# First attention of a two-layer model: denominators as a ones column of the values, the expert choice a batch earlier, a new TensorE order, semaphores in place of drains

### What is the reference?

```python
x = x + _L0_xattn_ref(_layernorm(x), ctx_512, Wq, Wkv, Wo)      # 16 heads, head size 8
x = x + _L0_ffn_ref(_layernorm(x), Wr, br, W1, b1, W2, b2)      # 8 experts, one a token
x = x + _L1_xattn_ref(_layernorm(x), ctx_512, ...)
x = x + _L1_ffn_ref(_layernorm(x), ...)

def _L0_xattn_ref(x, z, Wq, Wkv, Wo):
    Q = (x @ Wq.T).reshape(B, xN, 16, 8)
    K, V = (z @ Wkv.T).reshape(B, zN, 2, 16, 8)[:, :, 0], ...[:, :, 1]
    attn = softmax(einsum('bqhd,bkhd->bhqk', Q, K) * 8 ** -0.5, axis=-1)
    return einsum('bhqk,bkhd->bqhd', attn, V).reshape(B, xN, 128) @ Wo.T

def _L0_ffn_ref(x, Wr, br, W1, b1, W2, b2):
    expert_idx = argmax(x @ Wr.T + br, axis=-1)
    ...                                                          # two linear layers of that expert
```

### Which lines change?

1. A head's value block is 32 columns of which 8 held values and 24 zeros; the ninth is now set to ones, once, at the start. The product of weights and values so gives the denominator too, and the 16 denominator matmuls go. The four head groups now accumulate two and two into two column blocks of 128 in place of four into one, so the outputs, the transposes around the reciprocals and the scaling are 256 columns wide in place of 128, and the output projection is two accumulated matmuls in place of one. Its weights, twice as wide with rows of zeros, move to another place in SBUF.
2. The chain transpose, reciprocal, transpose, scaling on VectorE waits for the values; before, all but the scaling waited for the denominator matmuls alone.
3. The expert choice (largest logit, its index, mask) works on t3 in place of t4; the router's logits and counts move on TensorE from the end of a step to places ahead of the score columns, and the transpose for the router goes ahead of the projections.
4. In VectorE's step drains between dependent instructions become semaphore waits, and the instructions of different batches are interleaved.
5. ScalarE copies the router's transposed rows ahead of the queries, and GpSimd issues the two scatters at the end of its step in place of ahead of the second norm.

Cut to its core (left out: tile and semaphore declarations, the host's weight layout, bodies of `top_a`, `index_a`, `mask_a`, `positions_a`, `counts_a`, `weighted_a`, which are the instructions of `choose_a` and `dest_a` one by one, each with a semaphore):

```diff
+VSLOT, VGROUP = 544, 144
...
-        v_all = sb("vS", [P, 1024 + 32])
+        v_all = sb("vS", [P, VSLOT + 4 * VGROUP])
...
# TensorE
-            def denominators_a(t):
-
-                pe.wait_ge(s_aexp, t.n(2, 2))
-                for g in range(NG):
-                    for j in range(4):
-                        last = mm(dbank[32 * j:32 * j + 32, 0:P], dimcol[0:CTX, g, :],
-                                  weights_a(t, g)[:, j * P:(j + 1) * P], start=(g == 0), stop=(g == 3))
-                last.then_inc(s_aden, 1)
-
             def values_a(t):
                 pe.wait_ge(s_v, t.n(1, 1))
                 for g in range(NG):
                     for j in range(4):
-                        last = mm(obank[32 * j:32 * j + 32, 0:P],
-                                  vS[0:CTX, t.slot, (4 * g + j) * 32:(4 * g + j + 1) * 32],
-                                  weights_a(t, g)[:, j * P:(j + 1) * P], start=(g == 0), stop=(g == 3))
+                        at_v = VSLOT * t.slot + VGROUP * g - 16 * (g % 2) + 32 * j
+                        last = mm(obank[32 * j:32 * j + 32, g // 2 * P:g // 2 * P + P],
+                                  v_all[0:CTX, at_v:at_v + 32],
+                                  weights_a(t, g)[:, j * P:(j + 1) * P], start=(g % 2 == 0), stop=(g % 2 == 1))
                 last.then_inc(s_aval, 1)
...
             def half_a(at):
...
                     score_rows_a(u)
                 if h:
                     pe.wait_ge(s_zT, h.n(1, 1))
+                if t3:
+                    pe.wait_ge(s_xn, t3.n(1, 1))
+                    tr(m0[:, 256:384], xnR[:, t3.batch % 4, :], ident).then_inc(s_xnt, 1)
+                if h:
                     if u:
                         pe.wait_ge(s_v, u.n(1, 1))
                     mm(m1[:, 0:P], wqT0[:, :], zT[:, :], start=True, stop=True)
                     mm(m1[:, P:P + CTX], wkvT0[:, 0:P], cT[:, :], start=True, stop=True)
                     mm(m1[0:CTX, 256:384], cT[:, :], wkvT0[:, P:2 * P], start=True, stop=True)\
                         .then_inc(s_qps, 1)
-                if t3:
-                    pe.wait_ge(s_xn, t3.n(1, 1))
-                    tr(m0[:, 256:384], xnR[:, t3.batch % 4, :], ident).then_inc(s_xnt, 1)
                 if t4:
                     pe.wait_ge(s_lg, t4.n(1, 1))
                 if t5:
                     pe.wait_ge(s_cumr, t5.n(1, 1))
-                if t:
-                    denominators_a(t)
+                if t3:
+                    router_logits(t3, dbank, wrT0, E0)
                 if u:
                     pe.wait_ge(s_anm, u.n(1, 1))
                     if t2:
...
                     pe.wait_ge(s_oT, t2.n(1, 1))
                     if t3:
                         pe.wait_ge(s_xnT, t3.n(1, 1))
-                    mm(m0[:, 0:P], oT[:, t2.slot, 0:P], woT0[:, :], start=True, stop=True)\
+                    mm(m0[:, 0:P], oT[:, t2.slot, 0:P], woT0[:, 0:P], start=True, stop=False)
+                    mm(m0[:, 0:P], oT[:, t2.slot, P:2 * P], woT0[:, P:2 * P], start=False, stop=True)\
                         .then_inc(s_li1, 1)
+                if t4:
+                    router_counts(t4, dbank[:, P:2 * P], E0)
                 if u:
                     score_columns_a(u)
                 if t:
                     values_a(t)
-                if t and (t3 or t4):
-                    pe.wait_ge(s_adenT, t.n(1, 1))
-                if t3:
-                    pe.wait_ge(s_xnT, t3.n(1, 1))
-                    router_logits(t3, dbank, wrT0, E0)
-                if t4:
-                    router_counts(t4, dbank[:, P:2 * P], E0)
...
# ScalarE
+                if t3:
+                    act.wait_ge(s_xnt, t3.n(1, 1))
+                    af(xnT[:, :], m0[:, 256:384], ACT.Copy).then_inc(s_xnT, 1)
+                if h:
                     act.wait_ge(s_qps, h.n(1, 1))
...
-                if t3:
-                    act.wait_ge(s_xnt, t3.n(1, 1))
-                    af(xnT[:, :], m0[:, 256:384], ACT.Copy).then_inc(s_xnT, 1)
...
# GpSimd
-                if t5:
-                    if t5.off == 0 and isinstance(t5.i, int):
-                        pool.wait_ge(s_init, 16 * NINIT)
-                    pool.wait_ge(s_dest, t5.n(1, 1))
-                    pool.nop(nofuse=True)
-                    g_.indirect_dma_start(out=list0_d, out_offset=bass.IndirectOffsetOnAxis(
-                        ap=dest[:, t5.bs, 0:1], axis=0), in_=tokid[:, t5.bs:t5.bs + 1],
-                        in_offset=None).then_inc(s_sc[t5.bs], 16)
-                    g_.indirect_dma_start(out=xs_d, out_offset=bass.IndirectOffsetOnAxis(
-                        ap=dest[:, t5.bs, 0:1], axis=0), in_=xnR[:, t5.batch % 4, :],
-                        in_offset=None).then_inc(s_sc[t5.bs], 16)
...
+                if t5:
+                    if t5.off == 0 and isinstance(t5.i, int):
+                        pool.wait_ge(s_init, 16 * NINIT)
+                    pool.wait_ge(s_dest, t5.n(1, 1))
+                    pool.nop(nofuse=True)
+                    g_.indirect_dma_start(out=list0_d, out_offset=bass.IndirectOffsetOnAxis(
+                        ap=dest[:, t5.bs, 0:1], axis=0), in_=tokid[:, t5.bs:t5.bs + 1],
+                        in_offset=None).then_inc(s_sc[t5.bs], 16)
+                    g_.indirect_dma_start(out=xs_d, out_offset=bass.IndirectOffsetOnAxis(
+                        ap=dest[:, t5.bs, 0:1], axis=0), in_=xnR[:, t5.batch % 4, :],
+                        in_offset=None).then_inc(s_sc[t5.bs], 16)
...
# VectorE
+            dve.wait_ge(s_made, 2)
+            for s in range(2):
+                v_.memset(v_all[:, VSLOT * s:VSLOT * s + 4 * VGROUP].rearrange("p (g w) -> p g w", g=NG)[:, :, 0:P]
+                          .rearrange("p g (j c) -> p g j c", j=4)[:, :, :, D0:D0 + 1], 1.0)
...
+            def tokens_a(v):
+
+                s = v.bs
                 if positive(n := v.pair(32)):
                     dve.wait_ge(s_sc[s], n)
                 v_.tensor_scalar(tokid[:, s:s + 1], tokid[:, s:s + 1], 2.0 * P, None, ALU.add)
-                after()
-                v_.tensor_reduce(dest[:, s, 0:1], posw[:, 0:E0], AX.X, ALU.max).then_inc(s_dest, 1)
+
...
+            def denominators_a(t):
+
+                dve.wait_ge(s_aval, t.n(1, 1))
+                v_.transpose(out=denT[:, 0:2 * P], in_=obank[:, 0:2 * P]).then_inc(s_arec, 1)
+
             def reciprocals_a(t):
-                dve.wait_ge(s_aden, t.n(1, 1))
-                v_.transpose(out=denT[:, 0:P], in_=dbank[:, 0:P]).then_inc(s_adenT, 1)
-                after()
-                v_.reciprocal(rd[:, :].rearrange("p (b g) -> p b g", b=4),
-                              denT[:, 0:P].rearrange("p (b g x) -> p b g x", b=4, g=NG)[:, :, :, 0])
-                after()
-                v_.transpose(out=rS[:, 0:P].rearrange("p (h x) -> p h x", x=D0),
-                             in_=rd[:, :].unsqueeze(2).to_broadcast([P, HEADS, D0]))
+                dve.wait_ge(s_arec, t.n(3, 1))
+                v_.reciprocal(rd[:, :], denT[:, 0:2 * P].rearrange("p (m x) -> p m x", x=2 * D0)[:, :, D0])\
+                    .then_inc(s_arec, 1)
+
+            def spread_a(t):
+
+                dve.wait_ge(s_arec, t.n(3, 2))
+                v_.transpose(out=rS[:, 0:2 * P].rearrange("p (h x) -> p h x", x=2 * D0),
+                             in_=rd[:, :].unsqueeze(2).to_broadcast([P, HEADS, 2 * D0])).then_inc(s_arec, 1)
+
+            def attended_a(t):
+
+                dve.wait_ge(s_arec, t.n(3, 3))
+                v_.tensor_tensor(oT[:, t.slot, 0:2 * P], obank[:, 0:2 * P], rS[:, 0:2 * P], ALU.mult)\
+                    .then_inc(s_oT, 1)
             def half_a(at):
                 u, t, t2, t3, t4, h2 = at(0), at(-1), at(-2), at(-3), at(-4), at(2)
                 if u:
                     maxima_a(u)
                 if h2:
-                    norm_stats(st_h, xres[:, h2.batch, :], s_hvar)
+                    v_.bn_stats(st_h[:, 0:6], xres[:, h2.batch, :]).then_inc(s_hst, 1)
                 if u:
                     add_maxima_a(u)
-                if t:
-                    reciprocals_a(t)
+                if h2:
+                    dve.wait_ge(s_hst, h2.n(1, 1))
+                    v_.bn_aggr(st_h[:, 6:8], st_h[:, 0:6]).then_inc(s_hvar, 1)
+                if t2:
+                    dve.wait_ge(s_li1, t2.n(1, 1))
+                    v_.tensor_tensor(xres[:, t2.batch, :], xres[:, t2.batch, :], m0[:, 0:P], ALU.add)\
+                        .then_inc(s_res, 1)
+                if t4:
+                    dve.wait_ge(s_cum, t4.n(1, 1))
+                if t3:
+                    dve.wait_ge(s_lgps, t3.n(1, 1))
+                    v_.tensor_tensor(lg[:, 0:E0], dbank[:, 0:E0], br0[:, :], ALU.add).then_inc(s_lg, 1)
+                if t4:
+                    positions_a(t4)
+                if t2:
+                    if t3:
+                        dve.wait_ge(s_xn, t3.n(1, 1))
+                    dve.wait_ge(s_res, t2.n(1, 1))
```

(87 more changed lines are left out.)

### Where does the old version spend its time?

One profiled execution on the slowest core, in us unless ns is written; L12 is line 12 of the kernel. 1 busy time (PEld: TensorE's weight loads), 2 busy tenths in 40 slices (PEclk: granted clock), 3 DMA queues, 4 the chain that ended last, 5 costly groups with the idle time before them and its releaser, 6 DMA issues. The chain is left out here.

```text
span 2463.6 us, 92470 instructions
## 1 busy us (share of the span) xinstructions
PE 2215.4 (90%) x34600; PEld 1834.5 (74%) x34600; DVE 1767.3 (72%) x6038; ACT 1633.3 (66%) x3410; POOL 1538.9 (62%) x2510
## 2 busy tenths in 40 slices
PE   6999899985986999999999999999999999985555
PEld 4777677764885788888888888888888888873433
DVE  4777678764673677777778777777787778764568
ACT  4556556642553688888888888888888888873210
POOL 1545455552453567777777777777777777764556
PEclk9999999997997999999999999999999999995975
DMA  7243623212220011100000000000000000000248
GB/s 151 70 87 75 64 72 80 54 28 53 62 56 9 5 33 64 49 13 12 8 10 8 8 7 6 8 7 7 6 7 6 7 5 7 4 3 18 70 146 240
DMA packets 147879, 99.91 MB, mean 41 GB/s; under 512 B 47690, under 2 KB 129646, under 8 KB 147054
## 3 DMA queue, kind: packets, MB, share of 16 engines
q1 hardware_dynamic: 130798, 78.24, 13.6%
q0 software_dynamic: 16640, 15.76, 2.2%
HBM read 51.59 MB, written 56.80 MB: 44 GB/s over the span
## 5 line engine op out<-in xcount | busy, mean ns | idle before, releaser
L1739 DVE TENSOR_REDUCE rdx<-core 128x16 f32<-128x1920 f32 (+1 forms) x128 | 284.7, 2224 | 154.3 <-PE core L811 154.0
L1274 POOL DMA_INDIRECT xs_d<-xpay,dest x256 | 268.2, 1048 | 187.3 <-DVE st_x L1643 106.0
L1113 ACT ACTIVATE kbd<-core 128x1024 f32<-128x1024 f32 (+1 forms) x256 | 245.8, 1011 | 8.2 <-PE core L850 8.2
L811 PEld LDWEIGHTS core<-pTm,qT 32*128 32x128 f32 x4096 | 125.8, 186 | 98.1 <-ACT qT L1117 94.3
L845 PE MATMUL core<-qT,pTm 32*128 32x128 f32 (+1 forms) x4096 | 194.6, 306 | 0.4 <-ACT nm3T L1099 0.4
L1176 POOL TENSOR_SCALAR st_h<-st_h 128x1 f32<-128x1 f32 x192 | 45.3, 236 | 220.2 <-DVE st_h L1373 163.9
L845 PEld LDWEIGHTS core<-qT,pTm 32*128 32x128 f32 (+1 forms) x4096 | 162.0, 186 | 19.3 <-issue 10.9
L1130 ACT ACT_TABLE_LOAD x128 | 164.2, 1283 | 2.3
L1108 ACT ACT_TABLE_LOAD x124 | 159.1, 1283 | 2.2
L1428 DVE TENSOR_REDUCE rdx<-core 128x8 f32<-128x960 f32 x128 | 142.2, 1152 | 23.2 <-PE core L646 22.7
L797 PE MATMUL bank<-zT,wq 128*128 128x128 f32 x1024 | 150.0, 290 | 0.5 <-DVE oT L1666 0.5
(11 more groups left out here) (247 smaller groups left out, 6954.1 us busy)
## 6 DMA issues: line engine op xcount, KB each, us to landing
c_d<-zeros SPq DMA_DIRECT2D x64, 256.0 KB
big<-c_d SPq DMA_DIRECT2D x64, 256.0 KB
big<-in_w SPq DMA_DIRECT2D x3, 2048.0 KB, 8.5
qT<-xs_d SPq DMA_DIRECT2D x72, 64.0 KB
vS<-xs_d SPq DMA_DIRECT2D x64, 65.0 KB, 1.9
xs_d<-zeros SPq DMA_DIRECT2D x8, 512.0 KB
yb<-y_d SPq DMA_DIRECT2D x64, 64.0 KB
xs_d<-xpay,dest POOLq DMA_INDIRECT x256, 2.3
```

What stands on the lines that cost most here:

```text
L811: last = mm(core[:, g, c * T:(c + 1) * T], qT[r, s, c * P:(c + 1) * P], kT2[r, s, c * T:(c + 1) * T], start=True, stop=True)
L1113: af(pTb[0:u.T, 2 * k:2 * k + 2, :], core[0:u.T, 2 * k:2 * k + 2, :], ACT.Exp, scale=SCALE).then_inc(s_pexp, 1)
L1274: g_.indirect_dma_start(out=xs1_d, out_offset=bass.IndirectOffsetOnAxis(ap=dest[:, v.bs, k:k + 1], axis=0), in_=xpay[:, v.bs, k, :], in_of ...
L1739: v_.tensor_reduce(nm_part[0], core[:, :, 0:4 * T].rearrange("p g (c t) -> p g c t", c=4), AX.X, ALU.max, negate=True).then_inc(s_part, 1)
```

### How long did it take before?

| | before |
|---|---|
| median of 3 runs | 2458.78 us (2457.92 to 2459.23) |
| the profiled execution, its span | 2463.6 us |
| TensorE matmul busy | 2215.4 us (90%) |
| TensorE weight load busy | 1834.5 us (74%) |
| VectorE busy | 1767.3 us (72%) |
| ScalarE busy | 1633.3 us (66%) |
| GpSimd busy | 1538.9 us (62%) |

### What did the forecast say?

VectorE was to replace TensorE as the first attention's limit, at 7.4 us a step against 7.58. About 0.2 us a step saves 13 us, disturbed steps some 5 us more: 2442 us expected, between 2416 and 2468.

### Did it help?

Run time went up by 2.7%.

The changed kernel takes 2521.98 us, the median of 5 runs (2520.76 to 2539.23), against 2457.92 us for the kernel before, beside which it was run again: a ratio of 1.0271, interval 1.0242 to 1.0301. It is slower by 2.7%, outside the range that was given and on the other side.

What follows compares the result with a forecast made beforehand.

Steps and rivals of the forecast that it cites:

- an undisturbed step: First attention, one start of the score columns to the next: 7.58 us before the change, 7.4 us forecast after it.
- the sum's price for the later scatters: First attention: the 7.4 us step had no term for the scatters; only the slower case added 0.2 us for waiting.
- the way to the other side: Slower case: three chain handovers and the scatter wait cost 0.2 us more each; step 7.9 us, kernel 2480; slower: chance 0.23.
- the 1.08 us of denominator matmuls: First attention, TensorE: work removed from each step, which had set the end of the step before the transposes.
- the reciprocal chain: First attention, VectorE: starts when the values end, stands ahead of the next maxima, takes 1.8 us with handovers.
- VectorE takes over as the limit with a step of 7.4 us: First attention: VectorE replaces TensorE as limit; 2.16 + 0.1 + 1.8 + 2.22 + 1.12 = 7.4 us against 7.58.
- some 18 us: Kernel gain, all in the first attention: 13 us from about 0.2 us a step, some 5 us more from disturbed steps.
- the end of the values and the handover: First attention step, from the columns' start: 2.16 us to the values' end, then 0.1 us.
- the columns (1.12): First attention, maxima's end to the columns: handover 0.15, the add's 0.50 wait for the transposes, then 0.47; 1.12 us.
- the disturbed steps: First attention: steps 0.58 us longer on average should give back some 5 us with less work on TensorE.

### Why was the prediction wrong?

**The main cause: the scatters at the end of GpSimd's step closed a circle through the DMA.** The changed kernel took 2521.98 us where 2442 were expected and the kernel before took 2457.92. GpSimd's second norm writes the router's rows into a ring of four places, and may not write its place until the scatter issued in the step before has landed. With the scatter behind the norm, each norm waits for a scatter that went out after the norm before: in one of the longer steps norm and issue took 3.33 us and the landing another 7.33, 10.67 us in all, where an undisturbed step of the kernel before needed 7.58; in the mean a step went from 7.94 to 9.03 us. The norm's wait for the scatter grew from 14.0 us to 154.6 us in the stage, and VectorE's wait for the same landing, before it steps the token numbers, from 11.0 to 78.0. Two runs show it from both sides: the old kernel with only the scatters put last took 2546.97 us, 1.0346 times its time, and the changed kernel with only the scatters put first took 2438.47 us, 0.9919 times that of the kernel before.

**The step that failed** was the sum's price for the later scatters: nothing, and 0.2 us a step in the way to the other side. Measured, the first attention took 568.6 us with the scatters at the end of GpSimd's step and 481.5 with them at its start, all else equal: 1.38 us a step over 63 steps. The way to the other side was also added up wrongly: four times 0.2 us on a step of 7.4 are 8.2 us, not 7.9, which over 64 steps gives an estimate of about 2498 us in place of 2480; the measured time lies beyond both. The prediction followed TensorE and VectorE and took GpSimd's reordering for a shift of work off the path. It did not ask which later wait uses the landing, how many steps behind, and how long a landing takes. The profile before had a hint: in the norm's few waits for a scatter, 14.0 us in 3, the slack of the ring was already used up now and then.

**The rest of the mechanism that was forecast was borne out, its total in part by luck.** It said: the 1.08 us of denominator matmuls go, the reciprocal chain moves behind the values and ahead of the maxima, VectorE takes over as the limit with a step of 7.4 us, and the kernel gains some 18 us. With the scatters issued at the very start of GpSimd's step, an undisturbed step took 7.08 us: 2.23 to the end of the values and the handover (2.26 forecast), 1.63 for the reciprocal chain to the start of the maxima (1.8), 2.21 for the maxima, 1.01 to the columns (1.12). That run was 0.8% faster than the kernel before, by medians 19 us. The total agrees because two misses cancel: an undisturbed step gained 0.50 us where 0.2 was forecast, but the mean step gained 0.30 (7.94 to 7.64), so the disturbed steps gave nothing back where 5 us were forecast. That run holds all parts of the change, and the scatters in a place that the kernel before did not have; which part gives the gain, and what that place alone would give in the kernel before, no run shows.

**The rest of the change has one more condition.** With the scatters ahead of the second norm, where the kernel before had them, the kernel took 2486.87 us, 1.0104 times the kernel before: the 2.36 us of their issue delay the norm, and TensorE, whose order now wants the norm's result ahead of the projections, waited 72.8 us for it, against 14.1 in the kernel before. No run put the old TensorE order back, so that the order is the reason is read from the waits. Of the three places for one pair of transfers, the end cost 2.7%, the middle 1.0%, and the start gained 0.8%.

**The landing.** In the Trainium skill, "Perfetto Trace Analysis", section DMA Instruction — SWDGE (GPSIMD), the profile's end of such an instruction is when its descriptors are generated, not when the data has moved. The trace agrees: a scatter's row of the changed kernel ended at 487.53 us and the wait on it at 494.65. A wide gap of this kind is not seen in the instruction's own length, 0.96 us, only in who waits for it. In the Trainium skill, "DMA: Bandwidth & Descriptors", section Anatomy of one DMA — SWDGE (gpsimd) path, one transfer is fitted as 2.0 us and bytes over 436e3, an estimate of 2.15 us for these 65,536 bytes. Here 7.1 us were measured from the end of the issue, and the measurement decides. The second layer's scatters of 128 rows of 520 bytes are near the estimate in the same trace, a median of 2.3 us from issue to landing. Contention with the zero fills is not the reason: with the last fill issued at 186.1 us, a norm near 500 us still started 7.76 us after the issue. What the reason is stays open. The record points to the scatter of 128 single token numbers that is issued ahead of the rows: with a count of its own it landed a median of 4.8 us after its issue ended, the rows behind it 5.4 us, and the second layer has no such scatter. No run left it out.

**The clock.** The granted TensorE clock over the stage fell from 0.95 to 0.84, a mix of its two levels, 2.4 and 1.2 GHz, while TensorE's waits for the norm grew from 14.1 us to 73.9. In the step of 10.67 us the columns took 2.06 us at a granted 0.53, and 1.15 in an undisturbed step at 1.00. In that step this did not add to the time, since the circle of norm, issue and landing holds no TensorE work and the norm stood ready 4.11 us before the landing. What it added in other steps is not shown.

### What carries over to other kernels?

Before moving a transfer in an engine's order, find every wait on its landing, count the steps between issue and wait, and add up the circle: work before the issue, issue, landing, back to the same work; where that is longer than a step, the circle is the step. Read the landing from who waits for it, not from the length of the issuing instruction. The issue itself is also work of that engine: put it where nothing that others wait for comes right behind it.

### What did the runs show of the hardware?

VectorE's handover to itself by a semaphore was shorter than assumed, and mostly shorter than by a drain. In the run with the scatters at the start of GpSimd's step, the rows of the reciprocal chain:

```profile
396.06 0.45 DVE L1457 STREAM_TRANSPOSE denT<-bank 128x256 f32<-128x256 f32 x1 [0.81 <-PE bank L674]
...
396.55 0.25 DVE L1462 RECIPROCAL rd<-denT 128x16 f32<-128x16 f32 x1
...
396.83 0.45 DVE L1468 STREAM_TRANSPOSE rS<-rd 128x256 f32<-128x256 f32 x1
...
397.31 0.42 DVE L1474 TENSOR_TENSOR oT<-bank,rS 128x256 f32<-128x256 f32 x1
```

From the end of one to the start of the next are 0.04, 0.03 and 0.03 us, with a short instruction of another batch between each two; a step earlier the first of the three was 0.09 (389.37 to 389.46). In the kernel before, with drains, the transpose ended at 491.53, and next came:

```profile
491.62 0.25 DVE L1446 RECIPROCAL rd<-denT 128x16 f32<-128x16 f32 x1
491.95 0.31 DVE L1449 STREAM_TRANSPOSE rS<-rd 128x128 f32<-128x128 f32 x1
```

These gaps are 0.09 and 0.08 us, and nothing of another batch runs in them. So the comparison holds for semaphores and interleaving together, and no run parts the two. A transpose of 256 columns took 0.45 us where one of 128 took 0.31.
